# The main loop of a two-layer attention kernel rebuilt: scores in units of 512 queries over three PSUM banks, values one key tile behind, three row sums of a half on VectorE

### Which function is being tuned?

```python
def _L1_attn_ref(x, ln_gamma, ln_beta, Wq, Wk, Wv, Wo):   # B = 1, S = 2048, 16 heads, DIM_HEAD = 64
    xn = layer_norm(x, ln_gamma, ln_beta)
    q = heads(xn @ Wq)
    k = heads(xn @ Wk)
    v = heads(xn @ Wv)
    att = jnp.einsum('bhid,bhjd->bhij', q, k) / DIM_HEAD ** 0.5
    att = att + alibi_bias(S, N_HEADS)[None]      # head_scalars * -abs(i - j)
    p = jax.nn.softmax(att, axis=-1)
    out = jnp.einsum('bhij,bhjd->bhid', p, v)
    out = out.transpose(0, 2, 1, 3).reshape(B, S, INNER)
    return out @ Wo
x = x + _L0_attn_ref(_layernorm(x), ...)   # banded attention, 16 heads of 8
x = x + _L0_ffn_ref(_layernorm(x), ...)    # top-2 experts of rank 16
x = x + _L1_attn_ref(_layernorm(x), ...)   # the change acts here
x = x + _L1_ffn_ref(_layernorm(x), ...)    # gated, hidden size 384
```

### What does the change do?

- Scores go in units of 512 queries of one head over three PSUM banks, with one exponential of 512 columns for each unit; items have three banks in place of two.
- The values of a key tile follow as one block after the scores of the next key tile, also across the ends of halves and pairs. Items stand only behind units of scores. The output is copied out of PSUM at key tile 1 of the next half.
- One accumulator for each head and half holds the row sums: key tiles 4, 8 and 12 are added on VectorE (1024 columns an operation), the others on GpSimd, each after the one before it. In the last pair VectorE adds one head and GpSimd the other.
- The maxima are spread evenly from slot 20 to slot 118 of 128. The scaled distances are loaded from memory as a table for each head. The row of maxima is copied to SBUF and placed by a DMA as one row, where a product with a mask of 16 rows stood.
- The splitting of the projection weights moves from the start of a pair to its second half, and is made one pair earlier.

```diff
-POOL_SUMS = [1, 2, 4, 5, 6, 8, 9, 10, 12, 13, 14]
-DVE_SUMS = [3, 7, 11, 15]
-ND = len(DVE_SUMS)
-SCALE_AFTER = 6
+SUMS = NT - 1
+SCALE_AFTER = 7
+SPLIT_AFTER = 9
+VECTOR_SUMS = (4, 8, 12)
...
+NMX = 3
+PREP = [("proj", i, c) for i in range(2) for c in range(T // 512)] + [("value", c) for c in range(T // 512)]
 SLOTS = 4
+MAX_FROM, MAX_TO = 5 * SLOTS, 29 * SLOTS + 2
 def main_schedule():
-    prep = prep_items()
     slots = [[] for _ in range(2 * NT * SLOTS)]
-    for i in range(12):
-        slots[SLOTS + 2 + i].append(prep[i])
-    rest = prep[12:]
-    for q in range(2):
-        base = q * NT * SLOTS
-        for k, item in ((2 * SLOTS + 2, ("den", 0)), (2 * SLOTS + 3, ("den", 1)), (4 * SLOTS + 1, ("recip",)),
-                        (8 * SLOTS + 3, ("out", 0)), (9 * SLOTS + 1, ("out", 1))):
+    for i, item in enumerate(PREP):
+        slots[2 + i].append(item)
+    for base in (0, NT * SLOTS):
+        for k, item in ((3 * SLOTS + 2, ("den", 0)), (3 * SLOTS + 3, ("den", 1)), (5 * SLOTS + 1, ("recip",)),
+                        (11 * SLOTS + 1, ("out", 0)), (11 * SLOTS + 3, ("out", 1))):
             slots[base + k].append(item)
-    end = len(slots) - SLOTS
-    open_ = [k for k in range(MAX_FROM, end) if k // SLOTS % NT or k % SLOTS < 2]
-    backlog = at = 0.0
-    at = 0
-    for k in range(MAX_FROM, end):
-        J, part = k // SLOTS % NT, k % SLOTS
-        backlog = max(0.0, backlog - SLOT_TIME)
-        backlog += (J == 0 or J - 1 in DVE_SUMS) + 2 * (J == 1 and part < 2) + len(slots[k])
-        if k not in open_:
-            continue
-        quota = math.ceil((len(rest) - 1) * min(1, (open_.index(k) + 1) / (len(open_) - 2)))
-        placed = 0
-        while at < quota and (placed < 2 and backlog <= BACKLOG or k == end - 1):
-            item = rest[at]
-            slots[k].append(item)
-            backlog = max(0.0, backlog - 0.35) + 1
-            if item[0] == "mrow":
-                backlog += 2.5
-            elif item[2:] == (0, 0):
-                backlog += 2
-            at += 1
-            placed += 1
-    slots[end + 1].append(rest[-1])
+    maxima = [("max", h, t, c) for h in range(2) for t in range(NT) for c in range(T // 512)]
+    for i, item in enumerate(maxima):
+        slots[MAX_FROM + i * (MAX_TO - MAX_FROM) // len(maxima)].append(item)
+    slots[(MAX_FROM + MAX_TO) // 2 + 6].append(("mrow", 0))
+    slots[MAX_TO + 2].append(("mrow", 1))
     return slots
...
+S_BANK = [k % 3 for k in range(ROUND - 2)] + [0, 2]
+S_BACK = [next(d for d in range(1, ROUND) if S_BANK[k - d] == S_BANK[k]) for k in range(ROUND)]
+FIRST_EXP, FIRST_QK, FIRST_PV, FIRST_SUM = 4, 1, 2, 2
...
+def on_vector(n, J, h):
+    return h == 1 if is_last(n) else J in VECTOR_SUMS
...
-        accP = arena[:, 12288:14336].rearrange("p (h q) -> p h q", h=2)
-        accD = arena[:, 14336:16384].rearrange("p (h q) -> p h q", h=2)
+        acc = arena[:, 12288:16384].rearrange("p (b h q) -> p b h q", b=2, h=2)
         o_raw = sb("o_raw", [P, HALF], F32)
         o_nrm = sb("o_nrm", [P, HALF], F32)
-        dist = sb("dist", [P, TW], F16)
-        dist_h = sb("dist_h", [P, TW], F16)
-        junk = sb("junk", [P, 2, 512], F16)
+        dist_h = sb("dist_h", [P, 2, TW], F16)
+        mrow_s = sb("mrow_s", [NT, 2, P], F16)
...
-        MX = [ps[:, 6, :], ps[:, 7, :]]
-        S1 = [ps[:, 2 * h:2 * h + 2, :].rearrange("p b n -> p (b n)") for h in range(2)]
-        PV = ps[:, 4:6, :].rearrange("p b n -> p (b n)")
-        def await_bank(eng, b0, g):
-            eng.wait_ge(mx_free[g % 2], b0 + (g // 2 + 1))
-        def await_items(eng, b0, g):
-            eng.wait_ge(mx_free[0], b0 + (g // 2 + 2))
-            eng.wait_ge(mx_free[1], b0 + ((g + 1) // 2 + 1))
+        MX = [ps[:, 5 + j, :] for j in range(NMX)]
+        PV = ps[:, 3:5, :].rearrange("p b n -> p (b n)")
...
+            def max_row(h, a, n, g):
+                j = item_bank(g)
+                await_values((mx_free[j], freed_of_prep(j, g) if n is None else freed(j, n, g)))
+                sp.dma_start(QB[ROW_M:ROW_M + 1, a, h, :], mrow_s[:, h, :]).then_inc(mrow_dma[h], 16)
...
-                for n in range(2):
-                    q0 = HALF * Q + 512 * n
-                    S = S1[h]
-                    right = min(max(J - q0 // P, 0), 4)
-                    on_diag = 0 <= J - q0 // P < 4
-                    nc.tensor.matmul(S[:, 512 * n:512 * n + 512], KA[:, a, h, key], QA[:, a, h, q0:q0 + 512],
-                                     start=True, stop=False, skip_group_check=True)
-                    if right:
-                        last = nc.tensor.matmul(S[:, 512 * n:512 * n + right * P], KR[:, a, h, key],
-                                                QB[:, a, h, q0:q0 + right * P], start=False,
-                                                stop=right == 4, skip_group_check=True)
-                    if right < 4:
-                        last = nc.tensor.matmul(S[:, 512 * n + right * P:512 * n + 512], KL[:, a, h, key],
-                                                QB[:, a, h, q0 + right * P:q0 + 512], start=False,
-                                                stop=not on_diag, skip_group_check=True)
-                    if on_diag:
-                        d = 512 * n + right * P
-                        for part in range(2):
-                            last = nc.tensor.matmul(S[:, d:d + P], relu_w[:, :], diag[:, a, h, part, :],
-                                                    start=False, stop=part == 1, skip_group_check=True)
+                q0 = HALF * Q + 512 * n
+                S = ps[:, bank, :]
...
+            def values_of(a, H, J):
+                for n in range(2):
+                    pe.wait_ge(exp_done, units_before(H, J) + (FIRST_EXP + 3 + n))
+                    values(a, J, n)
...
-                    for h in range(2):
-                        pe.wait_ge(exp_done, G * 2 + (h + 1))
-                        scores(a, h, Q, J).then_inc(qk_done, 1)
-                        for i_, g in todo[h]:
-                            item(i_, 1 - a, b0, g, info)
-                    for JJ in ([J - 1] if J else []) + ([J] if J == NT - 1 else []):
-                        if JJ == 0:
-                            pe.wait_ge(pv_evac, H + 1)
-                        pe.wait_ge(exp_done, (H * NT + JJ) * 2 + 4)
-                        for x_ in range(2):
-                            values(a, JJ, x_)
-                            if JJ < J:
-                                for i_, g in todo[2 + x_]:
-                                    item(i_, 1 - a, b0, g, info)
+                    for u in range(UNITS):
+                        h, part = divmod(u, 2)
+                        if s == 0 and part == 0:
+                            pe.wait_ge(mrow_dma[h], n * 16 + 16)
+                        k = (2 * a + Q) * (NT * UNITS) + J * UNITS + u
+                        pe.wait_ge(exp_done, units_before(H, J) + (u + FIRST_EXP + 1 - S_BACK[k]))
+                        scores(a, h, Q, J, part, S_BANK[k]).then_inc(qk_done, 1)
+                        for i_, g in todo[u]:
+                            item(i_, 1 - a, n, g, info)
+                    if J == 1:
+                        pe.wait_ge(pv_evac, H + 2)
+                    if J:
+                        values_of(a, H, J - 1)
+                    else:
+                        values_of(a if Q else 1 - a, H - 1, NT - 1)
...
+            def evacuate(H):
+                act.wait_ge(pv_done, H * NT + (FIRST_PV + 1))
+                act.wait_ge(o_done, H + 1)
+                nc.scalar.copy(o_raw[:, :], PV).then_inc(pv_evac, 1)
...
-                        act.wait_ge(qk_done, G * 2 + (h + 2))
-                        act.wait_ge(pv_done, G + 1)
-                        old = (J - 2) % NT
-                        Ho = H if J >= 2 else H - 1
-                        if old in DVE_SUMS:
-                            act.wait_ge(sum_dve, Ho * (2 * ND) + (2 * ND + 2 * DVE_SUMS.index(old) + h + 1))
-                        else:
-                            k = POOL_SUMS.index(max(old, 1))
-                            act.wait_ge(sum_pool, Ho * (2 * len(POOL_SUMS)) + (2 * k + h + 3))
-                        nc.scalar.activation(Pr[:, h, J % 2, :], S1[h], ACT.Exp).then_inc(exp_done, 1)
-                        for i_, g in (todo[h] if h == 0 else todo[1] + todo[2] + todo[3]):
+                    if J == 1:
+                        evacuate(H)
+                    for u in range(UNITS):
+                        h, part = divmod(u, 2)
+                        k = (2 * a + Q) * (NT * UNITS) + J * UNITS + u
+                        act.wait_ge(qk_done, units_before(H, J) + (u + FIRST_QK + 1))
+                        if u == 0:
+                            act.wait_ge(pv_done, H * NT + (J + FIRST_PV))
+                        if part == 0:
+                            if J >= 2:
+                                await_sum(act, H, max(J - 2, 1), h)
+                            else:
```

(167 more changed lines are left out.)

226 lines of the change are left out of this document (106 added, 120 removed).

### What did one profiled run look like?

How to read it: one execution, slowest core, us unless ns; L and a number is a source line. 1 busy time by engine, 2 the same in 40 slices (tenths; PEclk the granted TensorE clock), 3 DMA queues, 4 the chain that set the end, 5 groups by cost and what they waited for, 6 DMA issues and landing times.

```text
span 2047.9 us, 28694 instructions
## 1 busy us (share of the span) xinstructions
PE 1692.9 (83%) x8644; PEld 657.9 (32%) x8660; DVE 1455.3 (71%) x2842; ACT 712.0 (35%) x853; POOL 1056.4 (52%) x518
## 2 busy tenths in 40 slices
PE   3676346888999888988998889988988898889986
PEld 2666321322232223322332223222322242223334
DVE  7888769677766776578757874787478747874356
ACT  4222320333243324332443334332523252324532
POOL 4665400364556455655555546455645465457870
PEclk9787776899999989998999999998989898989998
DMA  2000030120003000300030003000300030000001
GB/s 62 1 0 1 12 76 0 39 50 7 9 21 69 1 15 7 84 1 15 5 84 1 15 7 84 2 16 0 88 2 15 1 86 4 11 1 11 11 0 33
DMA packets 32846, 48.60 MB, mean 24 GB/s; under 512 B 14697, under 2 KB 22505, under 8 KB 32705
## 3 DMA queue, kind: packets, MB, share of 16 engines
q1 hardware_dynamic: 32704, 46.87, 10.0%
HBM read 16.18 MB, written 1.18 MB: 8 GB/s over the span
## 4 chain that ended last, share of the span: by engine, by line
PE 59%; DVE 13%; issue 9%; ACT 1%; DVEq 1%; ACTq 0%
PE ps L696 23%; PE ps L646 11%; PE ps L676 8%; DVE junk L1148 5%; PE ps L683 4%; PE ps L679 3%; DVE arena L1179 3%; PE ps L665 2%; PE ps L657 2%; PE ps L485 1%; DVE arena L1177 1%; PE ps L689 1%; PE ps L487 1%; PE ps L486 1%; PE ps L743 1%
## 5 line engine op out<-in xcount | busy, mean ns | idle before, releaser
L1366 POOL TENSOR_TENSOR arena<-arena 128x1024 f32<-128x1024 f32 x320 | 785.1, 2476 | 549.6 <-ACT arena L902 549.5
L902 ACT ACTIVATE arena<-ps 128x1024 f32<-128x1024 f32 x512 | 517.3, 1023 | 882.0 <-PE ps L683 305.3
L1148 DVE CUSTOM_DVE_ANT_0 junk<-ps,dist_h 128x512 f16<-128x512 f32 x896 | 594.6, 688 | 264.9 <-PE ps L646 257.9
L696 PE MATMUL ps<-arena 128*64 128x512 f32 x1024 | 564.7, 647 | 0.0
L698 PE MATMUL ps<-arena 128*64 128x512 f32 x1024 | 564.6, 647 | 0.0
L646 PE MATMUL ps<-KA,QA 128*128 128x512 f16 x896 | 339.5, 409 | 132.6 <-DVE mx L1148 102.0
L676 PE MATMUL ps<-QA,KA 128*128 128x512 f16 x1024 | 393.7, 384 | 12.6 <-ACT arena L902 6.8
L1179 DVE TENSOR_TENSOR arena<-arena 128x512 f32<-128x512 f32 x196 | 296.8, 1536 | 55.5 <-ACT arena L902 53.2
L646 PEld LDWEIGHTS ps<-KA,QA 128*128 128x128 f16 x896 | 79.7, 98 | 532.6 <-DVE mx L1148 287.4
L683 PE MATMUL ps<-QB,KL 128*128 128x512 f16 (+3 forms) x640 | 225.9, 353 | 0.0
L679 PE MATMUL ps<-QB,KR 128*128 128x512 f16 (+3 forms) x576 | 199.7, 347 | 0.0
(11 more groups left out here) (189 smaller groups left out, 1870.1 us busy)
## 6 DMA issues: line engine op xcount, KB each, us to landing
QA<-arena SPq DMA_DIRECT2D x32, 256.0 KB, 4.4
KA<-arena SPq DMA_DIRECT2D x32, 256.0 KB, 4.7
o_nrm<-rec_row SPq DMA_DIRECT2D x32, 256.0 KB, 3.8
QB<-arena SPq DMA_DIRECT2D x16, 256.0 KB, 5.0
KL<-arena SPq DMA_DIRECT2D x16, 256.0 KB, 5.5
KR<-arena SPq DMA_DIRECT2D x16, 256.0 KB, 6.0
w<-in_w SPq DMA_DIRECT2D x8, 192.0 KB, 3.7
diag<-in_diag SPq DMA_DIRECT2D x16, 64.0 KB
```

The source lines that it names most:

```text
L696: nc.tensor.matmul(PV[0:64, cs], V1[:, a, J, 0:64], Pr[:, 0, J % 2, cs], start=J == 0, stop=J == NT - 1)
L902: nc.scalar.activation(Pr[:, h, J % 2, :], S1[h], ACT.Exp).then_inc(exp_done, 1)
L1148: nc.vector.tensor_tensor_reduce(out=junk[:, g % 2, :], in0=bank, in1=dist_h[:, c0:c0 + 512], scale=1.0, scalar=-3.0e38, op0=ALU.add, op1= ...
L1366: nc.gpsimd.tensor_tensor(accP[:, h, :], accP[:, h, :], Pr[:, h, J % 2, :], ALU.add).then_inc(sum_pool, 1)
```

### What were the times without the change?

| | |
|---|---|
| median of 3 runs | 2051.34 us (2049.57 to 2053.18) |
| profiled execution's own time (span) | 2047.9 us |
| TensorE matmul busy | 1692.9 us, 83% |
| TensorE weight load busy | 657.9 us, 32% |
| VectorE busy | 1455.3 us, 71% |
| ScalarE busy | 712.0 us, 35% |
| GpSimd busy | 1056.4 us, 52% |
| DMA moved | 48.60 MB |

### Did it help?

Faster: a run takes 11.1% less time than it did.

The changed kernel takes 1819.7 us (median of 4 runs, 1819.36 to 1821.46) against 2050.65 us before; the ratio is 0.889, with a 95% interval of 0.886 to 0.8919. The profiled execution took 1817.7 us.

A forecast was written before the change was run, and what follows sets the result against it. TensorE, held up by VectorE, was taken to bound the main loop; about 90 and 5 us of waits, 60 clock, 45 switches, 10 elsewhere, together 210, less 10, gave 200 us: 1850 us, between 1775 and 1945.

The forecast's parts named there:

- the third term: Main loop on TensorE: fewer switches between values and maxima save 0.2 us in each of 224 key tiles, 45 us.
- VectorE's sums hold the banks, and about 95 us of bank waits come back: Before the maxima's matmuls: of 102 us waiting for VectorE to empty a bank about 90 return, and 5 of other waits.
- The clock rises from 0.94 to 0.98, 60 us: TensorE's granted clock over the 1480 us of seven pairs: rises from about 0.94 to 0.98, estimated to give 60 us.
- Fewer switches between values and maxima, 45 us: TensorE's main loop: fewer changes between value passes and maxima matmuls give 0.2 us in 224 key tiles, 45 us.
- Preparation and last pair, 10 us: Outside the main stretch: preparation and the last head pair give perhaps 10 us.
- GpSimd has little slack: GpSimd's row sums: with a product and three VectorE steps about 76 us in series, in a half that would take 92.
- 10 us for exponentials and new sum waits: Deducted from the 210 us gain: 10 us lost to the 512-wide exponentials and new waits on sums.
- The strongest way to the slower side: Serial sum chain per head: VectorE queues behind maxima and GpSimd, 7 us for each of 42 key tiles, 2090 us; slower 0.04.
- The rival that the third bank made the gain: Item banks, a rival from the follow-ups: two are too few whatever VectorE does, the third made the gain; no chance given.

### Why was the prediction right, and one term of it wrong?

The forecast was 1850 us, between 1775 and 1945; 1819.7 us was measured. The main cause of the outcome: **the kernel before lost its time where VectorE's row sums ran against GpSimd's**. Each VectorE sum of 512 columns that began within a GpSimd operation took 2106 ns in place of 685 ns, in the queue that also empties the banks of the maxima; TensorE ran out of banks and then lost its full clock as well. Moving the sums of key tiles 3, 7 and 11 to GpSimd, with nothing else changed, took the kernel before from 2053.0 to 1842.0 us, 211 of the 231 us that the whole change brings; a pair of heads then takes 179.6 us, and 179.7 in the rebuilt kernel. Making each of VectorE's sums and copies one operation of 1024 columns in place of two of 512, with the same columns added, gave 131 us (1924.0 us). In the rebuilt kernel VectorE still adds, but in the seven pairs 14 of its 84 sums met a GpSimd operation, where 96 of 168 had.

The forecast added up 95 us of waits, 60 us of clock, 45 us of switches and 10 us elsewhere, less 10 us. The profiled runs differ by about 99, 67 and 54 us in the seven pairs and 10 us outside them, so the size of the sum was mostly no luck. But the 54 us are what is left of TensorE's busy time and not of the switches alone, and undone by itself the third term was no gain.

- **VectorE's sums hold the banks, and about 95 us of bank waits come back: right.** TensorE's waits for banks in the seven pairs fell from 148.6 to 53.0 us, by 96 us, and its idle time by 99 us. The split was wrong: of the 102 us that were to give 90, 51 came back, and the other waits for banks gave 45 us in place of 5. The reason was in the profile of before: the 1497 ns of a sum were a mean of 685 and 2106 ns, and a sum of 1024 columns, alone, took 1222 ns. The prediction named contention but did not see that it doubled the cost of the old sums.
- **The clock rises from 0.94 to 0.98, 60 us: right.** The granted clock went from 0.93 to 0.98. Half of the time that TensorE was busy at the half clock is 83.5 us before and 16.8 us after, so about 67 us came back.
- **Fewer switches between values and maxima, 45 us: priced well, but no gain; the step that failed.** With the items put back between the values in the rebuilt kernel, TensorE's busy time rose by 25.7 us in seven pairs (about 34 us without the half clock's part) and an undisturbed key tile by 0.26 us, near the 0.2 us of the forecast. But idle time fell by 38.4 us, and the kernel took 1805.9 us, 14 us less. Nearly all of that idle time lay where VectorE was held, behind the reciprocal and its sums. The term counted TensorE's time alone and left out who empties the banks.
- **Preparation and last pair, 10 us: right.** 6 us before the loop, 4 us behind the seventh pair.
- **GpSimd has little slack: wrong.** With all 30 sums of a half on GpSimd the kernel took 1787.5 us, 32 us less, and TensorE waited 0.9 us for exponentials. GpSimd's chain of about 71 us and a product fit in a half of 88 us; the three groups of VectorE sums that the change keeps are a cost, not a relief.
- **10 us for exponentials and new sum waits: another wait took their place.** Waits on exponentials are 1.4 us in the seven pairs. What came new is the reciprocal of the denominators, which waits 3.66 us for a DMA in VectorE's queue ahead of the maxima; key tile 5 of a first half went from 3.9 to 10.4 us, with the half clock behind it, some 40 us in seven pairs by the trace (10.4 us less the 4.8 us of an undisturbed key tile). No run undid it alone.
- **The strongest way to the slower side**, sums of VectorE and GpSimd in one chain and fully exposed, did not come: in the seven pairs VectorE's sums took 1461 ns on average, and 70 of 84 met no GpSimd operation. The 2090 us given for it are not added up in the prediction (its 1850 us and the exposed 300 us would be 2150 us).
- **The rival that the third bank made the gain** is half true. In the rebuilt loop it is worth 107 us (1926.9 us with two), and as much with items between the values (1910.2 against 1805.9 us), for a reason that stays open; but the kernel before reaches the same time per pair with two banks once three groups of sums have gone. The gains of the parts therefore don't add: either way takes the same waits away.

### What carries over to other kernels?

When an engine empties the banks that TensorE waits for, look at the spread of its operations' durations, not at their mean: two clusters three times apart told here of a wait within the operation; fewer, wider operations lessened it, and moving three of the four groups off that engine took nearly all of it away. Price a stall of TensorE with the half clock behind it. Look also at what else stands in the emptying engine's queue: here a tiny operation that waits for a DMA cost some 40 us. And before a loop is rebuilt, try the one placement that the slow stretches point to: here it gave 211 of 231 us.

### What did the runs show of the hardware?

- A VectorE sum with both inputs in SBUF that begins within a GpSimd sum ends 0.54 to 0.56 us after GpSimd's operation at 512 columns and 1.08 to 1.09 us after it at 1024. It takes 2106 ns on average at 512 columns (685 alone) and 2350 ns at 1024 (1220 alone). An fp32 copy of 512 columns ends 0.28 to 0.29 us after it, 2411 against 406 ns. It works both ways: in the kernel before, 106 GpSimd sums that began within a VectorE sum or copy took 2659 ns, the other 214 took 2385 ns. The maxima, with one input in PSUM, took 0.68 to 0.69 us beside GpSimd's operations and without them.
- The granted clock magnifies the stalls: with key tiles of 8.2 to 8.7 us behind the sums it stood at 0.99 over the seven pairs, with 11.5 to 13.1 us at 0.93. Idle time of 160.6, 97.2 and 28.0 us in seven pairs (the kernel before, with wide sums, with the sums on GpSimd) came with an estimated 83.5, 10.6 and 1.6 us of clock. So wide operations took away 131 of the 211 us that removing three of the four groups took away.
